# Head products of four beats in one block, with a fifth probability buffer

### What is the reference?

```python
xn = layernorm(x)
# first layer: 16 heads of width 8
q, k = rotary(proj(wq, bq)), rotary(proj(wk, bk)); v = proj(wv, bv)
attn = softmax(einsum('bhqd,bhkd->bhqk', q, k) / sqrt(8))
out1 = einsum('bhqk,bhkd->bhqd', attn, v) @ wo.T + bo
# second layer: 8 heads of width 128, 8 experts, 2 chosen per head and token
q, k = xn @ q_w[h].T, xn @ k_w[h].T
v = sum_e gate_v[e] * (xn @ v_w[h, e])
ctx = softmax(q @ k.T / sqrt(128)) @ v
out2 = sum_{h, e} gate_o[h, e] * (ctx[h] @ o_w[h, e])
return x + out1 + out2
```

### What was edited?

The head products of beats b-4 to b-1 are issued together when b is 4, 8, ... 28, and those of the last four beats after the first scores of the second layer. A fifth probability buffer is added. It takes the space of the centred key weights, which now lie in that fifth buffer until the forms have been made from them. The rotation of the second layer's buffers is shifted so that it goes on from the beats.

```diff
--- before.py
+++ after.py
@@ -38,7 +38,7 @@
 
 KEY, QRY, VAL, SEL_V = 0, P, 2 * P, 3 * P
 SEL_O, W_IN = SEL_V + H2 * E2, SEL_V + 2 * H2 * E2
-PROBS = 4
+PROBS = 5
 
 ACT_TILES = NT - 2
 BATCH = ACT_TILES // 2
@@ -179,12 +179,13 @@
     xs_hi, xs_lo = sb(common, "xs_hi", [P, S], F32R), sb(common, "xs_lo", [P, S], F32R)
     gates = sb(common, "gates", [P, CELLS * E2])
     prob = sb(common, "prob", [P, PROBS, WIDE])
+
+    k_centred = prob[:, PROBS - 1, :].rearrange("p (h n) -> p h n", h=H2)
     ident = sb(common, "ident", [P, P])
     rest_s = sb(common, "rest_s", [P, REST_COLS])
     rs_b, rank_s, bo_s, bv_s = rest_s[:, 0:1], rest_s[:, 1:1 + E2], rest_s[:, 1 + E2:1 + E2 + P], rest_s[:, 1 + E2 + P:]
     wo1_s = sb(common, "wo1_s", [P, P])
     wqk_s = sb(common, "wqk_s", [P, H2, 2 * P])
-    k_centred = sb(common, "k_centred", [P, H2, P])
     form_s = sb(common, "form_s", [P, H2, P])
     q_f = sb(common, "q_f", [P, H2, QS])
     q_hi, q_lo = sb(common, "q_hi", [P, H2, QS], F32R), sb(common, "q_lo", [P, H2, QS], F32R)
@@ -415,7 +416,7 @@
             if s:
 
                 pool.wait_ge(d_filled, D_AT["N", s - 1] + 1)
-            slots = [(2 * s + i) % PROBS for i in range(2)]
+            slots = [(BEATS + 2 * s + i) % PROBS for i in range(2)]
             ins = pool.tensor_tensor(p_sum[:, :], prob[:, slots[0], :], prob[:, slots[1], :], ALU.add)
             ins.then_inc(prob_summed, 1)
             pool.wait_ge(prob_summed, s + 1)
@@ -650,7 +651,7 @@
                 else:
                     act.wait_ge(pv_used, 2 * (f - PROBS) + 2)
                     act.wait_ge(prob_summed, (f - PROBS) // 2 + 1)
-            act.activation(prob[:, f % PROBS, k % 2 * HALF:(k % 2 + 1) * HALF], drain(("S", s, k)), ACT.Exp,
+            act.activation(prob[:, (BEATS + f) % PROBS, k % 2 * HALF:(k % 2 + 1) * HALF], drain(("S", s, k)), ACT.Exp,
                            scale=SCALE2).then_inc(st_freed, 1)
 
         def move_context(s):
@@ -916,7 +917,7 @@
             pe.wait_ge(st_freed, ST_AT["S", s, k] + 1)
             for c in range(2):
                 t, at = 2 * k + c, (k % 2 * 2 + c) * QS
-                ins = pe.matmul(pv[:, 0:QS], v_f[s % 2][:, t, :], prob[:, (2 * s + k // 2) % PROBS, at:at + QS],
+                ins = pe.matmul(pv[:, 0:QS], v_f[s % 2][:, t, :], prob[:, (BEATS + 2 * s + k // 2) % PROBS, at:at + QS],
                                 start=t == 0, stop=t == NT - 1)
             ins.then_inc(pv_used, 1)
 
@@ -994,9 +995,9 @@
                 ins.then_inc(st_filled, 1)
             for item in BESIDE[b]:
                 work[item[0]](*item[1:])
-            if b and b % 2 == 0:
-                head_products(b - 2)
-                head_products(b - 1)
+            if b and b % 4 == 0:
+                for behind in range(b - 4, b):
+                    head_products(behind)
             if t == ROWS_BEAT and g < NG - 1:
                 turn_rows(g + 1)
         for items in STEPS:
@@ -1004,8 +1005,8 @@
                 work[item[0]](*item[1:])
                 if item == ("S", 0, 0):
 
-                    head_products(BEATS - 2)
-                    head_products(BEATS - 1)
+                    for behind in range(BEATS - 4, BEATS):
+                        head_products(behind)
 
     @block.vector
     def _(dve):
```

### What did one profiled run look like?

The page is one execution under the profiler, slowest core; times in us unless marked ns, Lnnn a source line. Parts: engine busy times, 40 slices in busy tenths (PEclk is TensorE's granted clock), DMA queues, the critical chain, the costliest instruction groups (busy, mean ns, idle before and its releaser), DMA issues.

```text
span 276.6 us, 4551 instructions; the slowest of 8 cores (275.0 to 276.6 us)
## 1 busy us (share of the span) xinstructions
PE 262.3 (95%) x1530; PEld 208.3 (75%) x1530; DVE 216.1 (78%) x623; ACT 156.3 (57%) x385; POOL 162.8 (59%) x115
## 2 busy tenths in 40 slices
PE   8988899898998999999999999999999999999982
PEld 8877676565675667878888788888888888888771
DVE  5798999699583636768987887987987888788476
ACT  2464897968769665736635634643653653461700
POOL 2462900413501750798597597597687868559870
PEclk9999999999999999999999999999999999999999
DMA  4800000020000201310211202202012002002000
GB/s 123 224 27 0 0 2 1 0 78 0 2 0 2 76 1 44 111 56 23 77 23 55 77 1 76 62 17 76 19 60 76 0 4 76 1 0 78 0 0 19
DMA packets 3480, 10.84 MB, mean 39 GB/s; under 512 B 385, under 2 KB 898, under 8 KB 3330
## 3 DMA queue, kind: packets, MB, share of 16 engines
q1 hardware_dynamic: 3312, 10.49, 12.4%
q10 hardware_dynamic: 146, 0.07, 0.1%
HBM read 10.43 MB, written 0.13 MB: 38 GB/s over the span
## 4 chain that ended last, share of the span: by engine, by line
PE 74%; DVE 10%; ACT 5%; POOL 4%; issue 4%; DMA 1%; POOLq 0%; DVEq 0%; ACTq 0%
PE psum L814 15%; PE psum L816 14%; PE psum L815 14%; PE psum L919 7%; PE psum L992 5%; PE psum L975 5%; DVE max_pad L1183 5%; PE psum L831 4%; PE psum L692 3%; PE psum L880 2%; POOL p_sum L419 2%; ACT prod L588 2%; ACT q_t L575 1%; DVE acc L1208 1%; DMA raw_o<-in_wo 1%
## 5 line engine op out<-in xcount | busy, mean ns | idle before, releaser
L588 ACT ACTIVATE prod<-psum,gates 128x128 f32<-128x128 f32 x192 | 54.6, 371 | 47.8 <-PE psum L816 47.8
L1208 DVE SCALAR_TENSOR_TENSOR v_f<-psum,gates,v_f 128x128 f32<-128x128 f32 x256 | 69.6, 342 | 6.0 <-PE psum L816 6.0
L814 PE MATMUL psum<-wv_hi,x_hi 128*128 128x512 f32 x128 | 56.8, 444 | 0.9 <-ACT q_t L575 0.9
L816 PE MATMUL psum<-wv_lo,x_hi 128*128 128x512 f32 x128 | 50.5, 395 | 0.0
L815 PE MATMUL psum<-wv_hi,x_lo 128*128 128x512 f32 x128 | 50.3, 393 | 0.0
L1183 DVE TENSOR_REDUCE max_pad<-psum 128x1 f32<-128x1024 f32 x32 | 38.2, 1217 | 7.3 <-PE psum L831 7.2
L633 ACT ACTIVATE prob<-psum 128x512 f32<-128x512 f32 x64 | 34.5, 604 | 10.9 <-PE psum L992 10.7
L1206 DVE TENSOR_SCALAR v_f<-psum,gates 128x128 f32<-128x128 f32 x64 | 19.5, 347 | 26.3 <-PE psum L816 26.2
L1208 DVE SCALAR_TENSOR_TENSOR acc<-psum,go,acc 128x128 f32<-128x128 f32 x128 | 34.5, 343 | 1.9 <-PE psum L816 0.7
L402 POOL TENSOR_TENSOR part<-prod 128x768 f32<-128x768 f32 x16 | 29.4, 1840 | 10.5 <-ACT prod L588 10.5
L372 POOL TENSOR_TENSOR wv_lo<-raw_v,wv_hi 128x1024 fp32r<-128x1024 f32 x8 | 19.1, 2394 | 24.6 <-ACT wv_hi L555 15.6
(11 more groups left out here) (157 smaller groups left out, 474.0 us busy)
## 6 DMA issues: line engine op xcount, KB each, us to landing
raw_v<-in_wv SPq DMA_DIRECT2D x8, 512.0 KB, 4.0
raw_o<-in_wo SPq DMA_DIRECT2D x8, 512.0 KB, 3.9
wqk_s<-in_wqk SPq DMA_DIRECT2D x1, 1024.0 KB, 7.6
x_all<-in_x SPq DMA_DIRECT2D x2, 256.0 KB, 3.5
w_in_s<-in_w_in SPq DMA_DIRECT2D x1, 256.0 KB, 5.0
out<-acc SPq DMA_DIRECT2D x1, 128.0 KB, 1.7
rest_s<-in_rest_in SPq DMA_DIRECT2D x1, 69.0 KB, 1.9
turns_s<-in_turns ACTq DMA_DIRECT2D x1, 64.0 KB, 4.8
```

Of the source, the lines that this page charges most:

```text
L588: ins = act.activation(prod[:, t, e, :], bank[:, e * P:(e + 1) * P], ACT.Copy, scale=gates[:, col:col + 1])
L814: pe.matmul(bank, l_hi, r_hi, start=True, stop=False)
L816: return pe.matmul(bank, l_hi, r_lo, start=False, stop=True)
L1208: ins = dve.scalar_tensor_tensor(out=outs[side], in0=src, scalar=g, in1=outs[side], op0=ALU.mult, op1=ALU.add)
```

### How fast was the old version?

| what | value |
|---|---|
| median of 3 runs | 278.63 us (278.4 to 278.64) |
| the profiled execution, its own time | 278.37 us |
| its span, slowest core | 276.6 us |
| PE busy over the span | 262.3 us (95%) |
| DVE busy from 30 to 50 us / from 70 to 90 us | 19.11 us / 12.38 us |
| ACT busy from 50 to 70 us / from 70 to 90 us | 15.62 us / 15.82 us |
| PE busy from 120 to 140 us | 20.00 of 20 us |
| head products, first and last start (L975) | 38.3 and 107.5 us |
| ACT idle for the last head products of a head group (L600) | 1.9 us in 4 times |

### What did the forecast say?

The prediction took PE as the limit of most beats from about 50 us, DVE nearly full before; 8 x 0.20 = 1.6 us removed, about 1.2 us left after DVE-paced blocks, giving 277.4 us, range 276.2 to 278.8 us.

### Did it help?

The kernel now needs 0.55% more time.

The kernel with blocks of four takes 280.08 us (279.78 to 280.31, 4 runs), against 278.54 us before: a ratio of 1.0055 with a 95% interval of 1.0038 to 1.0072. It is 1.54 us slower, where 1.2 us less was forecast, and outside the range of 276.2 to 278.8 us. The profiled execution took 279.78 us, with a span of 277.9 us.

What follows compares the result with a forecast made beforehand.

Steps and rivals of the forecast that it cites:

- What goes is half of the passages: In the 32 beats, half the switches between 128-column matmuls and 32-column head products go: 8 x 0.20 = 1.6 us of PE.
- reserve of 0.4 us: In the beats, the forecast cut PE's removed 1.6 us to about 1.2 us for blocks where DVE sets the pace.
- About two of the removed blocks: About two removed blocks of head products lie where DVE sets the pace, leaving about 1.2 of 1.6 us.
- DVE as the limit in the first beats: Before about 50 us DVE is nearly full, busy 19.11 of 20 us from 30 to 50 us.
- the share of 79% from 50 to 90 us: ACT, busy about 79% there, was expected to make up most of its longer waits while three single banks refill.
- 0.20 us in the forecast: Per block of head products, PE loses 0.09 us entering and 0.11 us leaving, 0.20 us together.
- the growth of a block from two to four: In the beats, a block of head products was to be 2.0 us long where it was 1.0 us.
- The prediction's way to a slower kernel: Four longer ACT waits and DVE short of filled pairs cost PE about 1 us each; about 280.5 us; slower: chance 0.17.
- the forecast of up to 1 us: After every eighth beat, ACT's four waits for finished sums, 1.9 us idle before, may each take up to 1 us more.

### Why was the prediction wrong?

**The main cause.** Four-beat blocks took the pairs of head products away from beats 2 and 22, where TensorE (PE) would otherwise wait for ScalarE (ACT) to drain one of three PSUM banks. There they had cost no time: without the pair of beat 22, the next beats came not a hundredth of a microsecond earlier. Put into the next block they cost 0.86 us each. With these two pairs put back and all else of the change kept, the kernel took 277.82 us, 0.78 us less than before; with these two moved and all other pairs left as they were, it took 280.76 us, about as slow as the whole change (280.08 us). The kernel before took 278.54 us beside the change and 278.60 us beside these two.

**The step that failed** was "What goes is half of the passages": the sum counted only the passages between the two kinds of matmuls and took the products to cost the same wherever they stand. PE's time was the limit in most beats, but not in all. The reserve of 0.4 us for "About two of the removed blocks" that lie in the first beats sized a lost saving of 0.20 us each, placed it in the first beats alone, and left the 0.86 us out that a pair hidden behind a wait costs when it is moved to a stretch where PE is the limit. It named DVE as the limit in the first beats; at beat 2 DVE was indeed as full as ACT (4.00 and 3.94 of 4 us), though PE's wait there ended with ACT, and at beat 22 it was ACT alone. Around beat 22 of the changed kernel, on the slowest core, ACT was busy 3.44 of 3.5 us while PE was busy 2.12 and DVE 0.41; the share of 79% from 50 to 90 us, from which the prediction argued that ACT would make up its delays, is an average that hid this. That ACT's load is what counted there was shown by taking 0.65 us of ACT's rounding ahead of it away: beat 25 came 0.50 us earlier, and the kernel took 279.10 us, 0.98 us less than the changed kernel.

**What was right, and its size.** Joining does save: a pair by itself costs up to 1.20 us and one that is joined 0.86 us, so 0.34 us for each joined pair where PE is the limit, against 0.20 us in the forecast. The miss was that the growth of a block from two to four was taken as 1.0 us and was 0.86 us. The Trainium skill, TensorEngine Tiling (Array Packing), section Tiling Modes, states that changing the tiling mode drains the engine. The trace agrees with a cost there: 0.33 us from a value product to the head products, against 0.24 us to scores; that a drain is what takes the 0.09 us is not shown.

**The beats add up.** The eight pairs gave back 0 + 1.13 + 1.20 + 0.68 + 0.89 + 0 + 1.20 + 1.18 = 6.28 us where they had stood, and cost 8 x 0.86 = 6.88 us in the blocks. Small drifts in beats between the blocks lost 0.65 us, and the fifth buffer gained 0.31 us. That is 6.88 + 0.65 - 6.28 - 0.31 = 0.94 us, which is how much later the second layer's heads start than before (median of the cores). Beat 14 gave only 0.68 us: with its pair gone PE waited 0.72 us for DVE there (core 0), so it had hidden a part of its pair too. Why beat 18 gave only 0.89 us is not shown.

**The rest, 1.54 - 0.94 = 0.6 us, is very likely the clock.** In the profiled execution, one core's granted clock fell to the lower level, 1.2 GHz, right behind the new waits, and it lost 1.56 us more than the others (2.89 less 1.33 at beat 25). The slowest core sets the time. In the other three runs of the changed kernel the slowest core has each time a mean granted clock of 0.992 or 0.993 over its span; nine cores of these three runs do, with spans of 278.2 us in the mean, and the other 15 have 277.4 us. In the 19 runs of the kernel before no core's mean is below 0.994. In the kernel with only the two pairs moved the clock fell on three cores of the profiled execution, and that kernel was 2.16 us slower where its other cores were 1.44 us late. In the three kernels in whose profiles no clock fell in the beats, time and start of the second layer, after less before, agree within 0.1 us: -0.78 and about -0.77 us with the two pairs put back, -0.30 and -0.31 with pairs everywhere and five buffers, +0.50 and +0.40 with the roundings moved. A mean over a span does not tell when the clock was low, so the split is inferred.

**The rivals.** The prediction's way to a slower kernel had ACT's longer waits for finished sums and starved banks of DVE cost 1 us each. ACT's wait for the sums did grow, from 1.9 to 5.3 us in all, 0.85 us for each of the four and within the forecast of up to 1 us, but it is 4.5 us in the kernel with the two pairs put back, which is faster than before, so it did not set the time. Nor did the length of a block: six blocks of four remain in that kernel. That this way's 280.5 us lies near the measured 280.08 us is chance, since its causes are not the ones found. The fifth buffer with its new place and order, with products in pairs, took 278.30 us, no slower than before.

### What carries over to other kernels?

Before work is moved on the engine that sets the pace, look beat by beat at what that engine does in the places the work leaves: work that needs no bank from the busy partner can be filler, and then it is free where it stands and costs time wherever it is moved to a place in which the engine is the limit (here 0 and 0.86 us for one pair). The check is quick: take the distance between the two neighbours of the work in the trace and see whether the partner is busy without a gap in between. Group only what stands where the engine is the limit, and leave the filler in place.

### What did the runs show that was not expected?

- A short wait can cost twice, though that the wait made the clock fall is inferred from their order. PE was busy 2.12 of 3.5 us in a wait for ACT, and behind it the granted clock stood at 0.50 to 0.53 for a stretch in which value products started every 0.43 us and not every 0.23 us: about 1.55 us for the core that met it. The same wait left other cores at full clock.
- With the fifth buffer alone, an exponential of ACT at beat 5 started 0.31 us earlier on all 8 cores, its idle time 0.41 us where it had been 0.72 us. Which instruction or load made the difference stays open.
- Seven of eight cores agree within 0.06 us in the difference of each beat over 70 us, and the kernel with the two roundings moved, profiled in an execution of its own, repeats the differences of beats 5 to 21 within 0.01 us. So beat times of this kernel can be compared from one profile each to well under 0.1 us, as long as no core's clock falls.
